# A four-layer graph network on one core: GpSimd waits for its own gathers to land ahead of every second quad

## The diff under test

A helper `landed` waits until the semaphore of quad q shows that all four of its transfers have landed, counting those of the passes before. In the loop over the quads of both attention passes GpSimd calls it for quad q - 1 ahead of every even q; for q = 0 it does nothing. The transfers, their order and all other engines' programs stay as they are.

```diff
+        def landed(engine, q, done, before=0):
+
+            if q >= 0:
+                engine.wait_ge(done[q % QUADS], 16 * QUAD * (before * quad_turns[q % QUADS] + q // QUADS + 1))
+
...
                 for q in range(NQ_FULL):
                     if q >= QUADS:
                         pool.wait_ge(agg, at_agg[f"{n}"] + QUAD * (q + 1) - SPAN)
+                    if q % 2 == 0:
+                        landed(pool, q - 1, quad_in, at_in[f"{n}"])
                     for t in range(QUAD * q, QUAD * (q + 1)):
                         nc.gpsimd.indirect_dma_start(
                             ring[:, t % SPAN, :], None, table,
```

## The computation

```python
# layer 2: graph attention, 8 heads of 16
alpha = einsum(x[src], a_src) + einsum(x[dst], a_dst)
alpha = where(alpha >= 0, alpha, 0.2 * alpha)
alpha = exp(alpha - maximum(segment_max(alpha, dst), 0)[dst])
alpha = alpha / maximum(segment_sum(alpha, dst)[dst], 1e-10)
out   = segment_sum(x[src] * alpha, dst)
# layer 3: query-key attention with an edge bias
s     = sum(Q[dst] * K[src]) * scale + (edge_attr @ We + be)
p     = exp(s - segment_max(s, dst)[dst]); p = p / segment_sum(p, dst)[dst]
out   = segment_sum(p * V[src], dst) @ Wo + bo
```

## Baseline

| | before |
|---|---|
| time, median of 3 runs | 4706.06 us (4705.86 to 4710.53) |
| profiled execution | 4699.1 us, its span 4697.3 us |
| GpSimd (POOL) busy | 3228.5 us, 69% |
| TensorE matmul (PE) busy | 2917.4 us, 62% |
| VectorE (DVE) busy | 2126.8 us, 45% |
| ScalarE (ACT) busy | 1490.4 us, 32% |
| mean granted TensorE clock | 0.698 |

### Profiler output for the unedited kernel

One profiled execution on the slowest core, in us unless ns is written; L12 is line 12 of the kernel. 1 busy time (PEld: TensorE's weight loads), 2 busy tenths in 40 slices (PEclk: granted clock), 3 DMA queues, 4 the chain that ended last, 5 costly groups with the idle time before them and its releaser, 6 DMA issues. The chain is left out here.

```text
span 4697.3 us, 57812 instructions
## 1 busy us (share of the span) xinstructions
PE 2917.4 (62%) x16167; PEld 2519.6 (54%) x16167; DVE 2126.8 (45%) x5291; ACT 1490.4 (32%) x3880; POOL 3228.5 (69%) x3309
## 2 busy tenths in 40 slices
PE   6755555536656444444444877887876677767766
PEld 5754445436653333333334766776764556656655
DVE  8853333324442001000002555555556677777777
ACT  3221111100004333333332444444443344444442
POOL 2557777777713777777775777777773777777774
PEclk7577776767877555555555677667677788888889
DMA  3553333337733111111113333333332555555553
GB/s 100 188 156 129 134 133 128 125 119 281 261 118 137 53 52 49 53 53 53 53 53 84 108 108 107 110 107 107 108 107 73 156 157 157 157 159 156 157 157 97
DMA packets 262094, 563.24 MB, mean 120 GB/s; under 512 B 70904, under 2 KB 83065, under 8 KB 260860
## 3 DMA queue, kind: packets, MB, share of 16 engines
q0 software_dynamic: 119856, 280.99, 21.1%
q1 hardware_dynamic: 131858, 265.37, 16.5%
q10 hardware_dynamic: 10090, 13.23, 0.9%
HBM read 410.82 MB, written 150.10 MB: 119 GB/s over the span
## 5 line engine op out<-in xcount | busy, mean ns | idle before, releaser
L714 POOL DMA_INDIRECT work<-rel_table,idx_b x808 | 770.9, 954 | 396.4 <-issue 245.9
L699 POOL DMA_INDIRECT msgs<-work,idx_a x808 | 811.3, 1004 | 289.9 <-issue 241.5
L730 POOL DMA_INDIRECT work<-gat_table,idx_a x808 | 775.6, 960 | 285.3 <-issue 276.8
L730 POOL DMA_INDIRECT work<-kv_table,idx_a x808 | 772.8, 956 | 283.5 <-issue 241.3
L1247 PE MATMUL banks<-work,arena 128*128 128x128 f32 x1616 | 413.7, 437 | 593.1 <-DMA work<-rel_table,idx_b 584.7
L797 ACT ACTIVATE arena<-iota,dst_local 128x128 f32<-128x128 f32 x1616 | 514.5, 389 | 651.2 <-PE banks L1016 647.0
L1247 PEld LDWEIGHTS banks<-work,arena 128*128 128x128 f32 x1616 | 355.7, 324 | 657.1 <-issue 657.1
L1029 PE MATMUL banks<-work,arena 128*128 128x136 f32 x3232 | 616.3, 351 | 28.1 <-ACT arena L804 21.0
L1029 PEld LDWEIGHTS banks<-work,arena 128*128 128x128 f32 x3232 | 571.2, 256 | 63.4 <-issue 45.7
L904 ACT ACTIVATE arena<-iota,dst_local 128x128 f32<-128x128 f32 x808 | 257.5, 389 | 554.1 <-PE banks L1247 554.1
L1375 DVE TENSOR_TENSOR acc<-acc,banks 128x544 f32 x404 | 288.0, 713 | 281.3 <-PE banks L1016 255.9
(11 more groups left out here) (320 smaller groups left out, 4654.0 us busy)
## 6 DMA issues: line engine op xcount, KB each, us to landing
work<-msgs SPq DMA_DIRECT2D x105, 516.0 KB, 5.9
attr<-turned_all SPq DMA_DIRECT2D x204, 256.0 KB
turned_all<-work SPq DMA_DIRECT2D x202, 256.0 KB, 3.5
w_rel<-turned_all SPq DMA_DIRECT2D x200, 256.0 KB, 2.7
msgs<-work,idx_a POOLq DMA_INDIRECT x808, 2.3
work<-rel_table,idx_b POOLq DMA_INDIRECT x808, 2.5
work<-gat_table,idx_a POOLq DMA_INDIRECT x808, 2.5
work<-kv_table,idx_a POOLq DMA_INDIRECT x808, 2.8
```

Source lines behind the costliest of these rows:

```text
L699: nc.gpsimd.indirect_dma_start(msgs_all, bass.IndirectOffsetOnAxis(ap=idx_a[:, t:t + 1], axis=0), msg_ring[:, t % SPAN, :], None).then_inc ...
L714: nc.gpsimd.indirect_dma_start(row_ring[:, t % SPAN, :], None, rel_table, bass.IndirectOffsetOnAxis(ap=idx_b[:, t:t + 1], axis=0)).then_in ...
L730: nc.gpsimd.indirect_dma_start(ring[:, t % SPAN, :], None, table, bass.IndirectOffsetOnAxis(ap=idx_a[:, t:t + 1], axis=0)).then_inc(quad_i ...
```

## Expected

GpSimd's gathers, one every 1.25 us, were taken to bound both attention passes. 100 waits each of 3.07 and 2.86 us add 593 us to 4706 us, less a little given back: 5285 us, 8 times in 10 between 5010 and 5330 us.

## On the chip

The edit cost 9.1% of the run time.

The changed kernel takes 5138.94 us (median of 8 runs, 5123.95 to 5149.15) against 4706.98 us before (8 runs): ratio 1.0912, 95% interval 1.0894 to 1.093, 432 us slower. The profiled execution has a span of 5148.0 us against 4697.3 us; the profiled run of the changed kernel was one of its longer ones, so the two spans differ by 450.7 us.

A forecast was written before the change was run, and what follows sets the result against it.

The forecast's parts named there:

- GpSimd sets the pace: In both attention passes GpSimd sends one gather every 1.25 us almost without break, so pausing it lengthens the span almost one for one.
- the strongest way to no change: TensorE, 82% busy in the first attention pass, and the tile chain set the pace; pauses vanish, time stays 4706 us.
- One hundred waits per pass: In each attention pass 100 added waits (q = 2, 4, ..., 200) hold the next gather; nothing overlaps with them; 593 us together.
- The forecast gave 14 us back: A little of the 593 us is given back where the later work had lagged behind the gathers.
- The landing of the gather ahead of a wait: It lands as late as each attention pass's last gather, 4.02 and 3.81 us, because no other gather is sent after it.
- The restart: After the landing GpSimd starts its next gather with the usual 0.30 us of issue; a wait costs 3.07 or 2.86 us.
- The rival sum: Gathers ahead of waits land as in the flow (2.48 and 2.8 us): 1.53 + 1.85 us, 338 us, about 5044 us; chance one in three.
- the forecast's own sum: Waits of 3.07 us in the first attention pass and 2.86 us in the second, 100 each: 593 us.

## Looking back

### Why the prediction was right about the direction and the rate-setter, and oversized the wait

The main cause: in each attention pass GpSimd stops 100 times until its last gather has landed, and each stop costs about 2.2 us of a stream that sets the pace. The gathers of the two passes take 210.2 and 233.1 us longer, 443.3 us of the 450.7 us between the two profiled spans. With the same wait for a quad that had landed long before, the kernel took 4712 us, ratio 1.000 (0.999 to 1.001); so it is the blocking alone.

- **GpSimd sets the pace: right.** The prediction argued that gathers leave every 1.25 us with hardly a wait for TensorE, while VectorE waits for their rows. The time followed the gathers almost one for one, and TensorE's busy share in the first pass fell with them (490 to 430 of 600 us). That the ring of 12 quads would hide the pauses behind TensorE's own pace, the strongest way to no change, is refuted.
- **One hundred waits per pass: right**, and next to nothing overlaps with them. The pauses lengthen the two passes by 343.6 + 361.5 - 200 x 1.25 = 455 us, the passes grow by 443 us. So some 12 us come back between the pauses. The forecast gave 14 us back (593 added to 4706 would be 5299), but where later work lags behind the gathers, and there nothing came back: from the last gather's start to the end of the span it is 52.6 us, before 52.7 us. (That each pass's last work follows its last gather closely, as the prediction says, none of its rows shows.)
- **The landing of the gather ahead of a wait, taken as 4.02 and 3.81 us: wrong.** This step failed. The prediction read those two durations from the last gathers of the passes and took "no gather follows" as their cause. In the changed kernel gathers that none follows mostly land after about 2.5 us in the first attention pass and 2.7 us in the second. The last gathers were late for another reason: they belong to padding tiles, which hold no edges and whose 128 indices all name one row. With true rows in these tiles the last gather of the first attention pass landed after 2.54 us, while that of the relation pass, left as it was, kept 3.73 us. And with that one row put into each gather ahead of a wait, the pauses grew to 4.56 and 4.32 us (medians) and the kernel took 5345 us. That is near the forecast of 5285 us, which had priced just such gathers.
- **The restart, taken as the 0.30 us between two gathers: wrong, in the other direction.** From the landing to the start of the next gather the chain shows 0.04 us and then 0.70 us. What GpSimd does in it stays open. A wait that was fulfilled beforehand shows none of this extra.
- **The rival sum, 338 us from landings of 2.48 and 2.8 us, had these right and missed for the restart.** With 0.74 instead of 0.30 us it becomes 338 + 200 x 0.44 = 426 us, beside 432 us measured. By medians of the pauses the same sum is 100 x (3.23 - 1.25) + 100 x (3.48 - 1.25) = 421 us. So the forecast of 593 us erred by +1.5 and +1.1 us a wait in the landing and by -0.44 us in the restart; the second error happened to take back a third of the first. The measured 5139 us lies between the two sums, 95 us above the rival's 5044 us and 146 us below the forecast of 5285 us. It is inside the range of 5010 to 5330 us because the range took in both sums, not because the forecast's own sum held.
- **The long pauses.** 21 of the 100 in the first pass last over 3.85 us, 10 in the second. Cutting the one-hot loads on the other queue from 256 KB to 8 KB halved their number in the first pass and left the time of the kernel at 5146 us, against 5139 us. So these loads are one cause of them, but a small one at this density of waits: in the first pass 22 of the gathers ahead of a wait had such a load issued close to their start (from 0.8 us before it to 1.0 us after), in the second pass none. The six longest, over 5 us in the second pass, each have a 16 KB packet of the queue of kind "instruction" under way at the landing; whether it delays them wasn't tested. They are not the ring's back-pressure: five of the six end with the gather's landing, after 4.44 to 4.83 us, and only one with sums of TensorE.

What the Trainium skill states fits this reading. Its page "DMA: Bandwidth & Descriptors", section "Anatomy of one DMA — SWDGE (gpsimd) path", gives a fixed part of about 2.0 us and bytes / 436e3 us for the data; from its figures an estimate for 128 rows of 136 and of 256 floats is 2.16 and 2.30 us. The traces have 2.47 and 2.69 us from the gather's start, so some 0.3 and 0.4 us more, and the measurement decides; the larger row is the slower one, as on the page. The page "Perfetto Trace Analysis", section "DMA Instruction — SWDGE (GPSIMD)", says that the end which the profiler gives such an instruction is the end of descriptor generation and not of the data; the trace agrees: the bar is 0.94 us and the landing 2.47 us. A reader who took the bars for the transfers would have found nothing to wait for.

### What to carry to other kernels

A wait for one's own transfer, on the engine whose issue rate sets the pace, costs landing plus restart less the pace, each time; here 2.47 + 0.74 - 1.25 = 1.96 us for the small rows and 2.69 + 0.74 - 1.25 = 2.18 us for the large ones before any disturbance. The same wait moved back to a quad that had landed long ago was free, though it then vouches only for that older quad. A duration taken from the last instance of a loop needs a look at its data first, since padding makes last iterations unlike the others.

### What the runs showed of the hardware that was not expected

- A gather whose 128 indices name one and the same row lands later than one of scattered rows: after 4.02 us against 2.54 us in the first attention pass with nothing else changed. Put ahead of every wait, such gathers lengthened the median pause by 1.33 us in the first attention pass and by 0.84 us in the second. Why the chip is slower on one row the traces don't tell, nor was another row tried than the one that the padding names.
- GpSimd begins its next gather 0.74 us after the transfer it waited for has landed, against 0.30 us between gathers in the flow.
- The cost of such a wait isn't linear in their number. Twice as many cost 1020 us instead of 864 us, 2.54 us each, since transfers of 256 KB on another queue were then issued close to the start of the last gather in many of the pauses (102 of 201 in the second pass) and delayed its landing by some 0.7 us there; with these cut to 8 KB the kernel took 5606 us instead of 5731 us. That is 894 us for 402 waits, 2.22 us each.
- With a wait ahead of every quad, 11 idle gaps of 1.30 us (one of them 1.60 us), which nothing in the trace released, appear in each attention pass, exactly 72 gathers (18 quads) apart, as ahead of the last gather here; none appear with a wait ahead of every second quad. At 1.0 us above the usual 0.30 us they make some 22 us of the 1020 us. What they are stays open.

```profile
4909.52 0.94 POOL L736 DMA_INDIRECT work<-kv_table,idx_a  x1 [2.50 <-DMA work<-kv_table,idx_a]
4911.76 0.94 POOL L736 DMA_INDIRECT work<-kv_table,idx_a  x1 [1.30 <-issue]
```
